# Mamba mixer: the skip term D*u through the bank of summed states, and the norm's small operations on VectorE

## The diff under test

The diagonal matrices of D go. ScalarE makes D*u for one block of 128 channels, and TensorE transposes it into the bank of summed states ahead of that block's states; the block's turn back is then a plain transpose. Of the norm, GpSimd keeps the two powers, the second three steps later (step 18); VectorE does the rest, at steps 14, 16 and 20.

```diff
-            def norm(st):          # GpSimd, at i == 15: nine small operations and two powers
-...
+            def root(src, dst, n):
+                pool.wait_ge(root_asked, n)
+                nc.gpsimd.tensor_tensor(dst[:, :], src[:, :], neg_half[:, :], ALU.pow).then_inc(root_made, 1)
...
                     if i == 15 and st.has(2):
-                        norm(st)
+                        root(var_eps, rstd, 2 * st.item(2) + 1)
+                    if i == 18 and st.has(2):
+                        root(ms_eps, rrms, 2 * st.item(2) + 2)
...
                 for t in range(TT):            # VectorE, measure(b)
-                    ins = nc.vector.bn_aggr(mv[:, t, :], stats[:, t, :])
-                ins.then_inc(mv_done, 1)
+                    nc.vector.bn_aggr(mv[:, t, :], stats[:, t, :])
+                dve.drain()
+                nc.vector.tensor_scalar(var_eps[:, :], mv[:, :, 1], EPS, None, ALU.add).then_inc(root_asked, 1)
+
+            def mean_square(st):
+                b = st.item(2)
+                dve.wait_ge(root_made, 2 * b + 1)
+                if st.has(1):
+                    dve.wait_ge(xh_ready, TT * b)
+                nc.vector.tensor_tensor(ms_eps[:, :], mv[:, :, 1], rstd[:, :], ALU.mult)
+                nc.vector.tensor_scalar(res_scale[:, :], rstd[:, :], 1.0, None, ALU.add).then_inc(norm_ready, 1)
+                nc.vector.scalar_tensor_tensor(out=res_shift[:, :], in0=mv[:, :, 0], scalar=-1.0, in1=rstd[:, :],
+                                               op0=ALU.mult, op1=ALU.mult).then_inc(norm_ready, 1)
+                dve.drain()
+                nc.vector.tensor_tensor(ms_eps[:, :], ms_eps[:, :], rstd[:, :], ALU.mult)
+                dve.drain()
+                nc.vector.tensor_scalar(ms_eps[:, :], ms_eps[:, :], EPS, None, ALU.add).then_inc(root_asked, 1)
+
+            def finish_norm(st):
+                dve.wait_ge(root_made, 2 * st.item(2) + 2)
+                nc.vector.tensor_tensor(h_scale[:, :], rstd[:, :], rrms[:, :], ALU.mult).then_inc(norm_ready, 1)
+                nc.vector.tensor_tensor(h_shift[:, :], res_shift[:, :], rrms[:, :], ALU.mult).then_inc(norm_ready, 1)
...
-            for c in range(CT):
-                nc.vector.tensor_scalar(skip[:, c, :], id_sb[:, :], dsk[:, c:c + 1], None,
-                                        ALU.mult).then_inc(skip_set, 1)
...
                     if i == 14 and st.has(2) and st.has(1):
-                        dve.wait_ge(norm_ready, 4 * st.item(2))
                         measure(st.item(2))
+                    if i == 16 and st.has(2):
+                        mean_square(st)
+                    if i == 20 and st.has(2):
+                        finish_norm(st)
...
+            def skip_u(st, o, c):              # ScalarE
+                h, b = st.half(o), st.item(o)
+                act.wait_ge(o_loaded, 16 * 2)
+                act.wait_ge(u_ready, CT * b + c + 1)
+                if c or st.has(o - 1):
+                    act.wait_ge(skip_in, CT * b + c)
+                nc.scalar.activation(skip[:, :], u_sb[h][:, c, :], ACT.Copy, scale=dsk[:, c:c + 1])\
+                    .then_inc(skip_made, 1)
...
+                    if i in (5, 11, 19) and st.has(0):
+                        skip_u(st, 0, 1 + (5, 11, 19).index(i))
+                    if i == UN - 1 and st.has(1):
+                        skip_u(st, 1, 0)
...
                 if kind == "Y":                # TensorE
                     f = take(st, kind, k)
-                    pe.wait_ge(skip_set, CT)
-                    nc.tensor.matmul(f[:, :], skip[:, k, :], u_sb[h][:, k, :], start=True, stop=False,
-                                     skip_group_check=True)
                     pe.wait_ge(y_out, CT * b + k + 1)
                     for t in range(TT):
-                        ins = nc.tensor.matmul(f[:, t * P:(t + 1) * P], y_sb[:, t, :], id_sb[:, :], start=False,
-                                               stop=(t == TT - 1), is_transpose=True, skip_group_check=True)
+                        ins = nc.tensor.transpose(f[:, t * P:(t + 1) * P], y_sb[:, t, :], id_sb[:, :])
                     ins.then_inc(y_full, 1)
...
                 pe.wait_ge(weighed, UN * b + i + 1)     # TensorE, add_up
-                if n == 0 and (c or st.has(o - 1)):
-                    pe.wait_ge(y_out, CT * b + c)
+                if n == 0:
+                    if c or st.has(o - 1):
+                        pe.wait_ge(y_out, CT * b + c)
+                    pe.wait_ge(skip_made, CT * b + c + 1)
+                    for t in range(TT):
+                        ins = nc.tensor.matmul(ps_y[:, t, :], skip[:, t * P:(t + 1) * P], id_sb[:, :],
+                                               start=(t == 0), stop=False, is_transpose=True, skip_group_check=True)
+                    ins.then_inc(skip_in, 1)
```

More of the change, by code:

```diff
@@ L1197, in mamba @@
         dsk = sb("dsk", [P, CT])
-        skip = sb("skip", [P, CT, P])
+        skip = sb("skip", [P, S])
         aneg = sb("aneg", [P, CT, N])
@@ L1203, in mamba @@
         ln_one = sb("ln_one", [P, 1])
-        minus = sb("minus", [P, TT])
-        eps = sb("eps", [P, TT])
+        var_eps = sb("var_eps", [P, TT])
+        ms_eps = sb("ms_eps", [P, TT])
         xin = kept["w_2a"][:, CT * S:CT * S + TT * D].rearrange("p (t d) -> p t d", t=TT)
@@ L1257, in mamba @@
         xin_loaded = sem("xin_loaded")
-        mv_done = sem("mv_done")
-        norm_step = sem("norm_step")
+        root_asked, root_made = sem("root_asked"), sem("root_made")
         norm_ready = sem("norm_ready")
@@ L1273, in mamba @@
         o_full, o_added = sem("o_full"), sem("o_added")
-        skip_set = sem("skip_set")
+        skip_made, skip_in = sem("skip_made"), sem("skip_in")
         sp_abs, sp_exp, sp_sum, sp_log, sp_back = (sem(n) for n in ("sp_abs", "sp_exp", "sp_sum", "sp_log", "sp_back"))
@@ L1441, in _ @@
         def _(pool):
-            pool.wait_ge(consts_set, 3)
+            pool.wait_ge(consts_set, 1)
             pool.wait_ge(ex_listed, 16)
@@ L1464, in add_experts @@
                                         ALU.add).then_inc(ex_added, 1)
-            def norm(st):
[L1467 to L1488, removed]
+            def root(src, dst, n):
+                pool.wait_ge(root_asked, n)
+                nc.gpsimd.tensor_tensor(dst[:, :], src[:, :], neg_half[:, :], ALU.pow).then_inc(root_made, 1)
             def finish_dt(st, o, k):
@@ L1555, in _ @@
             nc.vector.memset(neg_half[:, :], -0.5).then_inc(consts_set, 1)
-            nc.vector.memset(minus[:, :], -1.0).then_inc(consts_set, 1)
-            nc.vector.memset(eps[:, :], EPS).then_inc(consts_set, 1)
             nc.vector.memset(unit[:, :], 1.0).then_inc(set_up, 1)
@@ L1580, in _ @@
                                             ALU.mult).then_inc(set_up, 1)
-            dve.wait_ge(o_loaded, 16 * 2)
-            for c in range(CT):
-                nc.vector.tensor_scalar(skip[:, c, :], id_sb[:, :], dsk[:, c:c + 1], None,
-                                        ALU.mult).then_inc(skip_set, 1)
             def dt_relu(st, o, k):
@@ L2000, in add_up @@
                         ins = nc.tensor.matmul(ps_y[:, t, :], state[:, i % RING, j, t * P:(t + 1) * P], id_sb[:, :],
-                                               start=(n == 0 and j == 0 and t == 0), stop=(n == NP - 1 and j == 1),
+                                               start=False, stop=(n == NP - 1 and j == 1),
                                                is_transpose=True, skip_group_check=True)
```

## The program it belongs to

```python
def _rmsnorm(x, w, eps=EPS):
    var = jnp.mean(x * x, axis=-1, keepdims=True)
    return x * lax.rsqrt(var + eps) * w
def step(hst, inp):
    dt_t, B_t, C_t, u_t = inp
    dA = jnp.exp(dt_t[..., None] * A)
    dBu = dt_t[..., None] * B_t[:, None, :] * u_t[..., None]
    hst = dA * hst + dBu
    y = jnp.einsum('bdn,bn->bd', hst, C_t)
    return (hst, y)
...
y = jnp.swapaxes(ys, 0, 1) + u * D
y = y * jax.nn.silu(z)
return y @ out_proj_w
...
x = x + _L0_attn_b_ref(_layernorm(x, axis=-1), ...)   # layernorm, then _rmsnorm, then the mixer
```

## The kernel as it stood

| what | value |
|---|---|
| time, median of 3 | 2694.81 us (2693.14 to 2697.46) |
| the profiled execution | 2696.18 us, span 2693.7 us, mean granted clock 0.973 |
| TensorE busy | 2489.5 us (92%) |
| VectorE busy | 2159.6 us (80%) |
| ScalarE busy | 1862.9 us (69%) |
| GpSimd busy | 1900.4 us (71%) |
| scan, VectorE | 512 x 2.27 us |
| states by C, GpSimd | 512 x 2.37 us |

### Profiler output for the unedited kernel

One profiled execution on the slowest core, in us unless ns is written; L12 is line 12 of the kernel. 1 busy time (PEld: TensorE's weight loads), 2 busy tenths in 40 slices (PEclk: granted clock), 3 DMA queues, 4 the chain that ended last, 5 costly groups with the idle time before them and its releaser, 6 DMA issues. The chain is left out here.

```text
span 2693.7 us, 42402 instructions
## 1 busy us (share of the span) xinstructions
PE 2489.5 (92%) x15462; PEld 1927.0 (72%) x15462; DVE 2159.6 (80%) x2201; ACT 1862.9 (69%) x2843; POOL 1900.4 (71%) x1213
## 2 busy tenths in 40 slices
PE   5999999699699999999999999999999999988894
PEld 4888887466367777777777777777777777777563
DVE  6788886564189889889898898988989989898564
ACT  3656656266478787787887877878778778774562
POOL 1221211342289999999999999989989889898572
PEclk8999999799799999999999999999999999999897
DMA  2111211522223043131330422303203123061233
GB/s 54 56 62 47 70 47 36 143 83 70 84 93 115 28 131 106 42 126 39 116 127 21 138 67 69 127 2 126 100 28 126 29 99 119 2 189 42 68 108 130
DMA packets 143234, 219.64 MB, mean 82 GB/s; under 512 B 27076, under 2 KB 109892, under 8 KB 143044
## 3 DMA queue, kind: packets, MB, share of 16 engines
q1 hardware_dynamic: 134884, 194.84, 22.8%
q0 software_dynamic: 8160, 22.29, 2.9%
HBM read 174.56 MB, written 42.53 MB: 81 GB/s over the span
## 5 line engine op out<-in xcount | busy, mean ns | idle before, releaser
L1525 POOL TENSOR_TENSOR m_state<-m_state,m_c_all 128x1024 f32<-128x1024 f32 x512 | 1199.9, 2369 | 99.4 <-DVE m_state L1627 98.6
L1627 DVE TENSOR_TENSOR_SCAN m_state<-m_decay,m_ps_d 128x1024 f32<-128x1024 f32 x512 | 1145.2, 2272 | 121.1 <-ACT m_decay L1685 67.7
L1685 ACT ACTIVATE m_decay<-m_dt,m_aneg 128x511 f32<-128x511 f32 x1024 | 664.0, 710 | 13.0 <-DVE m_state L1627 11.9
L1987 PEld LDWEIGHTS m_ps_d<-m_bdiag,m_duT 128*128 128x128 f32 x4096 | 494.0, 193 | 83.3 <-issue 66.2
L2000 PE MATMUL m_ps_y<-k_ident,m_state 128*128 128x128 f32 x4096 | 519.5, 273 | 14.4 <-ACT m_y L1718 8.5
L2000 PEld LDWEIGHTS m_ps_y<-k_ident,m_state 128*128 128x128 f32 x4096 | 464.9, 141 | 77.3 <-issue 58.5
L1987 PE MATMUL m_ps_d<-m_bdiag,m_duT 128*128 128x128 f32 x4096 | 505.2, 277 | 11.5 <-DVE m_state L1627 10.0
L1615 DVE TENSOR_TENSOR m_ps_d<-m_ps_u,m_b_all 128x1024 f32<-128x1024 f32 x256 | 315.6, 1233 | 38.6 <-ACT m_ps_u L1735 22.7
L1890 PE MATMUL m_ps_f<-k_w_2a,k_w_1b 128*128 128x512 f32 x512 | 245.2, 603 | 4.4 <-DVE m_dt L1593 2.1
L1915 PE MATMUL m_ps_f<-m_up,k_w_1b 128*128 128x512 f32 x512 | 232.0, 596 | 0.7 <-ACT m_up L1801 0.7
L280 POOL TENSOR_TENSOR a_trig_lo<-a_trig,a_trig_hi 128x2048 fp32r<-128x2048 f32 x16 | 75.3, 4708 | 160.7 <-ACT a_trig_hi L560 160.7
(11 more groups left out here) (233 smaller groups left out, 4211.1 us busy)
## 6 DMA issues: line engine op xcount, KB each, us to landing
m_c_all<-m_bc_rows SPq DMA_DIRECT2D x128, 512.0 KB, 6.7
m_b_all<-m_bc_rows SPq DMA_DIRECT2D x64, 512.0 KB, 7.1
out<-m_xw SPq DMA_DIRECT2D x32, 512.0 KB, 3.3
a_w_2a<-x SPq DMA_DIRECT2D x16, 512.0 KB, 4.7
a_xres<-x SPq DMA_DIRECT2D x16, 512.0 KB, 5.5
x<-a_xout SPq DMA_DIRECT2D x16, 512.0 KB, 3.3
k_w_2a<-x SPq DMA_DIRECT2D x16, 512.0 KB, 4.3
m_xw<-out SPq DMA_DIRECT2D x16, 512.0 KB, 8.6
```

What stands on the lines that cost most here:

```text
L1525: nc.gpsimd.tensor_tensor(s, s, c_all[:, n, :, :], ALU.mult).then_inc(weighed, 1)
L1627: nc.vector.tensor_tensor_scan(state[:, r, :, :].rearrange("p n t -> p (n t)"), decay[:, r, :, :].rearrange("p n t -> p (n t)"), ps_d[i % ...
L1685: ins = nc.scalar.activation(decay[:, r, j, 1:S], dt_sb[:, c % DR, 1:S], ACT.Exp, scale=aneg[:, c, n:n + 1])
L1987: ins = nc.tensor.matmul(ps_d[1][:, j, t * P:(t + 1) * P], duT[:, c % DR, t, :], bdiag[:, n // 2, TT * j + t, :], start=True, stop=True)
```

## A guess before measuring

TensorE, busy about 391 of 400 us, was taken to bound the mixer; losing 4.1 us and gaining 2.0 nets 2.05 us per sample, about 33 over 16, of which about 27 arrive: 2668 us, range 2654 to 2691.

## Timing with the edit

The kernel now needs 0.94% more time.

The kernel after takes 2722.93 us (median of 4 runs, 2721.08 to 2727.25), beside 2695.89 us for the kernel before on the same chip: ratio 1.0094, 95% interval 1.0081 to 1.0107. The forecast was 2668 us.

A forecast was written before the change was run, and what follows sets the result against it.

The forecast's parts named there:

- VectorE gains eight tiny operations and drains, an estimated 1 us a sample.: VectorE, norm part: eight added tiny operations and drains cost an estimated 1 us per sample, besides a wait for GpSimd's second power.
- TensorE sets the pace, and its 33 us come back as 27.: Mixer: TensorE is the bound; net 2.05 us per sample, about 33 us over 16 samples, of which about 27 arrive.
- The reading that GpSimd is not the bound: Mixer: GpSimd loses 18 us of work between stretches while TensorE does the same number of instructions, 2472 and 2471.
- The 363 us given for GpSimd: Mixer: low end of GpSimd's stated busy time, 363 to 385 us in stretches of 400 us.
- it did get 2 us free: GpSimd's norm chain of about 4.0 us keeps two powers of 1.0 us; 2 us free, worth little beside TensorE.
- The multiplications that TensorE lost: TensorE: four multiplications by a diagonal per sample go, two passes of 1.02 us together each, so 4.1 us.
- Its 16 transposes of D*u: TensorE gains 16 transposes into the state sum, 0.127 us each, so 2.0 us per sample.
- the net saving: TensorE: 4.1 us lost against 2.0 us gained, net 2.05 us per sample, about 33 us over 16 samples.
- ScalarE's four passes: ScalarE gains four passes of about 0.6 us; those at steps 11 and 19 also wait for TensorE and can delay a decay.
- Up to 1 us of waiting for the second power.: VectorE would ask at 1584.70 us for a power ready about 1585.6 us: up to 1 us per sample, partly in slack.
- The strongest way to the other side: Waits for power and skip product each delay scans about 1.5 us per sample: 15 us slower, 2710 us; chance of slower 0.07.

## Looking back

### Why the prediction was wrong

**The main cause.** Two small products on VectorE, 128 x 4 elements with both inputs in SBUF, stood behind GpSimd's product of states: 2.33 and 1.87 us each in the middle of the mixer instead of about 0.15 us, in 14 of 16 samples. They began 0.03 and 0.49 us behind the start of a GpSimd product and ended when it ended. With the same arithmetic, steps and waits for GpSimd, but made column by column with no instruction that reads two SBUF tensors, the kernel took 2699.81 us against 2722.93 us: 22 to 23 us of the 27 us lost, although that form has 24 instructions in place of 7. Two such products a sample added to the kernel before, with no wait of their own, cost 17.8 us by themselves; in most samples one of the two stood, the longest 2.32 us. The Trainium skill, SBUF — State Buffer, section Who interferes with whom, says that a VectorE instruction with two SBUF inputs contends with a GpSimd instruction that reads SBUF, since its second input comes through the read interface they share, and that the shared ports are an exclusive lock, so that the one that comes second is blocked. For the product of states the trace agrees, with the ends at 1587.45 beside 1587.44 us. For GpSimd's powers it does not: they read SBUF too, and 14 of the added products ran inside one in 0.15 us. All of VectorE's long instructions with two input tensors in the kernel before have one in PSUM and one in SBUF (the scan, the product with B, the gate, the sum for dt, the residual), and none of these groups grew by more than 4 ns: the scan's mean is 2272 ns before and 2273 after.

**"VectorE gains eight tiny operations and drains, an estimated 1 us a sample."** This step failed by size. Two groups of them held VectorE for 2.95 and 1.87 us in one sample, 4.8 us in all, of which some 3.9 us is standing. The estimate took the price of a small operation from its size and did not ask what ran beside it. Over the whole run the two products took 33.0 and 26.9 us; 32 undisturbed ones would take 5 us, so VectorE stood 55 us.

**"TensorE sets the pace, and its 33 us come back as 27."** This step failed too. With all multiplications by the diagonals taken out, 4.1 us a sample or 65 us in all, and nothing put in their place, the kernel became 18.7 us faster, 0.29 us for each microsecond. With D*u moved to ScalarE and the bank of states, and the norm left on GpSimd, it became 10.8 us faster for the 33 us forecast, 0.33 for each. TensorE was busy 391 of 400 us by the profile, but it shares the pace with VectorE, which was busy 357 to 362 us. There 32 us of standing, put into the kernel before by two spare products a sample (37.2 us busy less 5), cost 17.8 us, 0.55 us for each. The reading that GpSimd is not the bound, because TensorE kept its rate of instructions when GpSimd's work fell, says nothing about VectorE, whose work did not fall. (The 363 us given for GpSimd is 362.45 in the row, which changes nothing.)

**The account of the loss.** With only the norm's small operations moved, the kernel lost 41.8 us; with only D*u moved, it gained 10.8 us. Together that is a loss of 31 us, beside the 27 to 29 us measured for both. By the 0.55 us for each microsecond of the spare products, the 55 us of standing are an estimated 30 us. By the rate of the column form (22 to 23 us for 31 us less on VectorE, 2 us a sample, so about 0.7) they are about 39 us. Both lie below 41.8 us, and the column form is still 16.3 us slower than the kernel with only D*u moved (2683.53 us). The traces, one execution of each, show where that rest lies. From the start of the first scan to the start of the last, the kernel with only D*u moved takes 1728.2 us, the column form 1734.1 and the whole change 1759.8. So of the 31.6 us that the norm part costs in this stretch, 25.7 go with the standing form of the products.

Most of the rest lies ahead of the first scan, which began at 748.1 us in the column form and at 738.4 us with only D*u moved. VectorE runs its list in order, and for the first sample it has 16 filter matrices to make there (3.23 us, behind a DMA) before its part of the norm; in the kernel before, GpSimd worked out the norm meanwhile. ScalarE needs the norm's result. The end of the statistics (m_mv) and ScalarE's start (m_xw), first in the kernel before, then in the whole change:

```profile
679.75 0.38 DVE L1570 BATCH_NORM_AGGREGATE m_mv<-m_stats 128x2 f32<-128x6 f32 x4
684.41 2.07 ACT L1848 ACTIVATE m_xw<-k_w_2a,m_res_shift,m_res_scale 128x256 f32<-128x256 f32 x4 [1.70 <-POOL m_h_shift L1488]
...
680.78 0.38 DVE L1550 BATCH_NORM_AGGREGATE m_mv<-m_stats 128x2 f32<-128x6 f32 x4
684.24 3.23 DVE L1581 TENSOR_SCALAR k_w_1b<-k_ident,m_cw 128x128 f32<-128x128 f32 x16 [2.83 <-DMA k_w_1b<-w_in]
689.63 2.07 ACT L1859 ACTIVATE m_xw<-k_w_2a,m_res_shift,m_res_scale 128x256 f32<-128x256 f32 x4 [5.87 <-DVE m_h_shift L1573]
```

That is 4.3 us before and 8.5 us after, and 10.1 us in the column form. The prediction did not have this cost. How much of it reaches the end was not measured apart: from 680 to 740 us the granted clock also differed between these executions, from 0.73 (column form) to 0.84 (only D*u moved).

**What held.** GpSimd's norm took 4.0 us before and the two powers take 1.04 + 1.02 us after, so it did get 2 us free, and it turned them into more waiting for scans: 103.6 us from 1200 to 2400 us in place of 70.8. The multiplications that TensorE lost had their size, 45.0 us in eleven samples, 4.1 us each. Its 16 transposes of D*u had 26.7 us in eleven samples, 2.4 us each where 2.0 were forecast, so the net saving was 1.7 us a sample, 27 us and not 33. ScalarE's four passes took 0.71 us each, not 0.6, and cost nothing that shows: with them left out, the ratio to before was 0.9962, with them 0.9965.

**"Up to 1 us of waiting for the second power."** It did not come in the steady part. The power ended at 1600.06 us and VectorE asked at 1600.53 us; the idle time before that product is 0.0 us in ten samples. Only in the first two samples did VectorE wait for it, 1.1 us each. The cost lay in the product that follows the wait. The strongest way to the other side, 2710 us by delayed scans, had the direction and named the wrong wait.

### What to carry to other kernels

Before small work is moved to VectorE beside a GpSimd that is nearly always busy, look at where the operands lie: an instruction of 0.15 us with two SBUF tensors can last until the long GpSimd product that it meets is through, and here the handshake with GpSimd made it meet one in 14 of 16 samples. Instructions with a per-partition scalar did not stand here, and neither did this kernel's long ones with an operand in PSUM. Look also at the first round of a pipeline: the engine that takes over the work may have its set-up to do first. In a pipeline of several engines, a busy share of 98% does not prove the bound: take a piece of the work out and see how much of it comes back.

### What the runs showed of the hardware

- The standing is part of the VectorE instruction's duration and in no list of waits. It shows in the mean of a group of tiny instructions (2333 ns beside 163 ns for the same operation three instructions later, with 0.1 us of idle time before it in ten samples).
- A tensor times a per-partition scalar, with all of it in SBUF, did not stand: 64 such instructions took between 263 and 275 ns with two scalars, and 64 between 201 and 215 ns with one, though in the sample looked at they ran inside GpSimd's product, 1687.83 to 1689.72 us within 1687.77 to 1690.14.
- Not every GpSimd instruction holds VectorE: in the kernel before with two spare products of two SBUF tensors a sample, 14 of them ran in 0.15 us while the trace has GpSimd in a power of four elements, one from 1687.43 to 1687.58 us inside 1686.91 to 1687.93. The same instruction at the same step took 1.42 us when it met a product of states. The profile's spans on GpSimd are rough, but the 14 meetings agree.
- A multiplication by a diagonal matrix, 128 x 512 in float32, took 1.02 us on TensorE; the four transposes that replace it took about 0.6 us (26.7 us for 44 groups of four).
